# Flamingo gated block (cross-attention and top-2 of 8 experts) on one core: a first expert unit of fixed size, interleaved with the end of the attention phase

## The chip, the core and the metric

One Trainium2 chip, one of its cores. The metric is the device time of one launch in microseconds (us). The kernel before: 1912.84 us, median of 3 runs (1909.44 to 1914.32).

## What is computed

16 batches of 100 query rows of width 512 attend over 722 context rows each, in 16 heads of 32; then each of the 1600 rows goes through the two experts (of 8) that its router scores highest.

```python
x = x + tanh(g_xattn[0]) * xattn(layernorm(x), ctx, mask, W_q, b_q, W_k, b_k, W_v, b_v, W_o, b_o)
xf = layernorm(x).reshape(1600, 512)
logits = xf @ Wr + br                                  # 8 experts
thresh = top_k(logits, 2)[0][:, 1:2]
weights = softmax(where(logits >= thresh, logits, -inf))
h = gelu(einsum('td,edh->eth', xf, W1) + b1, approximate=False)   # 512 -> 2048
expert_out = einsum('eth,ehd->etd', h, W2) + b2                   # 2048 -> 512
x = x + tanh(g_ffn[0]) * einsum('etd,te->td', expert_out, weights)
```

The inputs are drawn with seed 0. Counting the choices of this reference on them gives, for experts 0 to 7: 571, 304, 703, 213, 591, 283, 181, 354 rows (3200 in all). Of expert 0's rows, 551 come from batches 0 to 14.

## The kernel before, in words

Every large product is made of three float32r products: a high and a low part of each operand, with low times low left out. The high part is a copy on ScalarE (ACT), the low part a subtraction on VectorE (DVE) or GpSimd (POOL).

**Attention phase** (`attention_phase`). One instruction stream per engine, written out by hand; semaphores tie them. The prologue (`tensor`, lines 597 to 617, and its counterparts in `scalar`, `vector` and `sync`) splits the key, value and query weights and makes batch 0's keys (4 units of 12 matmuls and then 3 value units of 12, for each half of the context) and its queries. The three weights are staged one after another in the tile `prob`: `load_w(n)` (L259) waits until DVE has made the low part of weight n-1 (semaphore `w_lo`). Then `iteration(b)` runs 16 times with four head groups g: scores of batch b, softmax, values, and beside them the projections of batch b+1 and the output, the layernorm and the routing of batch b-1. In the last iteration there is no next batch, so nothing is projected. In it ACT and POOL also split the first four of 16 weight tiles of expert 0 (`first_high` L1293, `first_low` L1300); a tile is 128 of the 2048 hidden columns of W1 and W2.

The routing of batch b-1 runs on DVE in the steps `gate` (L886), `gate_weights` (L895), `choices` (L903), `choose` (L912), `slots_of` (L918) and `keep_choices` (L926). POOL then scatters the batch's 100 rows twice with an indirect DMA into a table in DRAM, `expert_slots`, 2048 rows for each expert (`scatter` L1128). After the last iteration all this is done for batch 15 with nothing beside it, and then DVE works out from the eight counts the table of units (L1034 to L1069): for each unit its size in chunks of 128 rows (2 or 3), its first row and its expert. An expert's rows are cut into units of at most 384 rows, by `unit_sizes` (L82).

**Expert phase** (`expert_phase`). SyncE (SP) waits for `dispatched`, loads three chunks of `expert_slots` (L1324), waits for the table and then loads weights. TensorE (PE) transposes the rows (L1359), and then, for j from 0 to 15, `first(j)` (L1366, 12 matmuls of `size`*128 columns into `ph`, L1374), and from j = 2 on `second(j - 2)` (L1378, 3 matmuls of 512 columns for each chunk into `py`, L1386 to L1388). ACT applies Gelu (L1431) and makes the high part of the weights (L1416); DVE splits the hidden values (L1471, L1473); POOL makes the low part of the weights (L1536). When a unit is done, DVE adds the bias (L1482) and POOL stores its rows back (L1557). `over_units` (L1261) is a dynamic loop with branches on values that are read from the table; `by_size` (L1274) branches to the body for 2 or for 3 chunks. After the last unit the rows are gathered by their slot, weighted and added to the residual.

Buffers that limit the order: 4 raw pairs of weight tiles (`RAW`), 8 split tiles (`RING`), 3 banks `ph`, 4 split hidden tiles (`HRING`). Expert tiles 4 and up, `xr`, `xh`, `xl` and the like lie in SBUF over tiles of the attention phase, and the three `ph` banks and `py` lie over its PSUM tiles in the same way.

## Time and profile before

| what | us |
|---|---|
| median of 3 runs | 1912.84 |
| the profiled execution, its own time | 1911.13 |
| span of its trace | 1909.6 |
| PE busy (matmuls) | 1743.4 (91%) |
| POOL busy | 1060.3 (56%) |
| DVE busy | 983.4 (51%) |
| ACT busy | 853.9 (45%) |
| mean granted TensorE clock | 0.955 of full speed |

All times in rows are microseconds from the start of the span, if not marked ns. A row of a timeline gives start, duration, engine, line of the kernel, operation, output and inputs, shape and count; in square brackets the idle time of the engine before it and what released it. "issue" means that the profile shows nothing that it waited for. SPq, PEldq and so on are the instruction queues (sequencers) of the engines. In a table of busy time by stretch the columns are: stretch, its length, busy us (and count) of PE, PEld, DVE, ACT and POOL, granted clock, busy share of the DMA engines, GB/s. A row of durations has the least, the median and the longest in ns, then the first and last start. Matmul ends are modelled and overlap, so the distance between two starts is the time that one takes.

### The profile page before, as it was taken

Reading aid. Unit: us, or ns where it says so; the run is one execution under the profiler, and the core shown is the slowest. Engines: PE = TensorE matmul, PEld = TensorE weight load, DVE = VectorE, ACT = ScalarE, POOL = GpSimd, SP = SyncE. Lnnn points to the kernel's source line nnn. Section 1 sums busy time; section 2 is a strip of 40 time slices with the busy share of each in tenths; the row PEclk is TensorE's granted clock in tenths of the full one; section 3 lists DMA queues with packets and bytes.
Section 4 is the critical chain, followed back from the end, with each engine's and each line's share of the span. In section 5 each row is a group of like instructions: output and inputs, shape, how many; then the busy total and the mean of one; then the engine's idle time right before and its main releaser. Section 6 shows DMA issues by size and latency. Waiting matters only on the chain.

```text
span 1909.6 us, 37631 instructions
## 1 busy us (share of the span) xinstructions
PE 1743.4 (91%) x13506; PEld 1427.8 (75%) x13507; DVE 983.4 (51%) x2157; ACT 853.9 (45%) x1485; POOL 1060.3 (56%) x787
## 2 busy tenths in 40 slices
PE   5999999999999999999999863999999999999990
PEld 5777777777777777777777642989999899898880
DVE  3556676666666657666666653243323342433425
ACT  3455445454544544545554440454434453544420
POOL 2345555555555555555555352567465585766764
PEclk9999999999999999999999855999999999999995
DMA  6222222123123222312312203355344364544545
GB/s 202 80 62 66 74 70 95 44 69 104 36 78 95 73 67 69 95 45 69 104 35 80 102 18 131 128 172 197 126 148 153 118 212 159 187 159 149 195 120 179
DMA packets 103422, 208.37 MB, mean 109 GB/s; under 512 B 11344, under 2 KB 62224, under 8 KB 102652
## 3 DMA queue, kind: packets, MB, share of 16 engines
q1 hardware_dynamic: 90364, 173.96, 28.2%
q0 software_dynamic: 10880, 28.34, 4.8%
q10 hardware_dynamic: 2048, 4.33, 0.7%
q8 instruction: 84, 1.38, 0.3%
q14 instruction: 46, 0.38, 0.1%
HBM read 149.03 MB, written 57.54 MB: 108 GB/s over the span
## 4 chain that ended last, share of the span: by engine, by line
PE 77%; DVE 8%; issue 7%; ACT 5%; DMA 2%; POOL 1%; DVEq 0%; POOLq 0%; ACTq 0%; SPq 0%
PE ph L1374 17%; PE py L1387 6%; PE py L1386 6%; PE py L1388 6%; PE psc L474 5%; PE po L489 4%; PE pa L364 4%; PE pa L372 3%; PE pt L509 3%; PE pa L365 3%; PE pa L366 3%; PE pa L374 3%; PE pa L373 3%; PE pm L474 2%; PE pt L422 2%
## 5 line engine op out<-in xcount | busy, mean ns | idle before, releaser
L1536 POOL TENSOR_TENSOR wl<-wraw,wh 128x1024 fp32r<-128x1024 f32 x172 | 409.0, 2399 | 171.4 <-ACT wh L1416 166.9
L688 ACT ACTIVATE prob<-prob,mkey 122x400 f32<-122x400 f32 x384 | 218.1, 620 | 206.9 <-DVE prob L816 206.5
L1471 DVE CAST hh<-ph 128x384 fp32r<-128x384 f32 x176 | 98.2, 558 | 408.5 <-ACT ph L1431 408.5
L1087 POOL TENSOR_TENSOR acc<-prob 122x800 f32<-122x800 f32 x64 | 121.6, 1900 | 317.9 <-ACT prob L688 317.9
L1374 PE MATMUL ph<-xh,wh 128*128 128x384 f32 (+1 forms) x704 | 224.6, 319 | 12.4 <-issue 12.4
L1431 ACT ACTIVATE ph<-ph,b 128x384 f32<-128x384 f32 x176 | 97.6, 554 | 302.2 <-PE ph L1374 302.1
L1374 PE MATMUL ph<-xh,wl 128*128 128x384 f32 (+1 forms) x704 | 224.3, 319 | 0.0
L1374 PE MATMUL ph<-xl,wh 128*128 128x384 f32 (+1 forms) x704 | 223.8, 318 | 0.0
L816 DVE TENSOR_TENSOR prob<-psc,shift 122x400 f32<-122x400 f32 x256 | 134.5, 567 | 157.9 <-PE po L489 150.0
L364 PE MATMUL pa<-ch,wkh 128*128 128x366 f32 x512 | 190.9, 373 | 25.9 <-DVE onesr L998 13.5
L834 DVE CUSTOM_DVE_ANT_0 junk<-pm,mrow 100x732 bf16<-100x732 f32 x128 | 117.9, 921 | 150.4 <-PE psc L447 125.7
L1386 PE MATMUL py<-wh,hh 128*128 128x512 f32 x464 | 183.5, 395 | 2.6 <-DVE hl L1473 2.6
L1387 PE MATMUL py<-wl,hh 128*128 128x512 f32 x464 | 182.9, 394 | 0.0
L1388 PE MATMUL py<-wh,hl 128*128 128x512 f32 x464 | 182.7, 394 | 0.0
L1416 ACT ACTIVATE wh<-wraw 128x1024 fp32r<-128x1024 f32 x172 | 178.6, 1050 | 0.0
L365 PE MATMUL pa<-cl,wkh 128*128 128x366 f32 x512 | 170.7, 333 | 0.0
L366 PE MATMUL pa<-ch,wkl 128*128 128x366 f32 x512 | 169.9, 332 | 0.0
L699 ACT ACTIVATE diag<-ident,mx 100x100 fp32r<-100x100 f32 x256 | 93.5, 376 | 163.9 <-DVE mx L834 162.4
L372 PE MATMUL pa<-wvh,ch 128*122 128x512 f32 x384 | 161.8, 421 | 0.3 <-ACT vv L664 0.3
L374 PE MATMUL pa<-wvl,ch 128*122 128x512 f32 x384 | 151.4, 394 | 0.0
L373 PE MATMUL pa<-wvh,cl 128*122 128x512 f32 x384 | 151.0, 393 | 0.0
L1374 PEld LDWEIGHTS ph<-xh,wh 128*128 128x128 f32 x704 | 133.8, 190 | 21.3 <-issue 14.5
(183 smaller groups left out, 3939.9 us busy)
## 6 DMA issues: line engine op xcount, KB each, us to landing
wraw<-in_W SPq DMA_DIRECT2D x176, 512.0 KB, 4.5
expert_slots<-zero SPq DMA_DIRECT2D x32, 1024.0 KB, 9.7
craw<-in_ctx SPq DMA_DIRECT2D x16, 732.0 KB, 5.7
craw<-in_ctx SPq DMA_DIRECT2D x16, 712.0 KB, 5.4
xr<-expert_slots SPq DMA_DIRECT2D x10, 768.0 KB
expert_slots<-y POOLq DMA_DIRECT2D x7, 768.0 KB, 4.0
xn<-in_x SPq DMA_DIRECT2D x16, 200.0 KB
x<-in_x SPq DMA_DIRECT2D x16, 200.0 KB
```

The source lines that it names most:

```text
L364: pe.matmul(o, wh, ch[half][:, c, :], start=(c == 0), stop=False)
L365: pe.matmul(o, wh, cl[half][:, c, :], start=False, stop=False)
L366: last = pe.matmul(o, wl, ch[half][:, c, :], start=False, stop=(c == DC - 1))
L372: pe.matmul(o, xh, wvh[:, c, :], start=(c == 0), stop=False)
L373: pe.matmul(o, xl, wvh[:, c, :], start=False, stop=False)
L374: last = pe.matmul(o, xh, wvl[:, c, :], start=False, stop=(c == DC - 1))
L688: act.activation(prob[0:KT, t, :], prob[0:KT, t, :], ACT.Exp, bias=mkey[:, bass.ds(NT * b + t, 1)], scale=SCALE).then_inc(p_ready, 1)
L1374: last = pe.matmul(ph[j % PH][:, 0:cols], w, x[:, c, 0:cols], start=(k == 0), stop=(k == 3 * DC - 1))
L1386: pe.matmul(py[:, s, :], h_h, wh[j % RING][:, 1, :], start=a, stop=False)
L1387: pe.matmul(py[:, s, :], h_h, wl[j % RING][:, 1, :], start=False, stop=False)
L1388: last = pe.matmul(py[:, s, :], h_l, wh[j % RING][:, 1, :], start=False, stop=b)
L1536: pool.tensor_tensor(wl[j % RING][:, :, :], wraw[(j // 2) % RAW][:, :, j % 2, :], f32(wh[j % RING][:, :, :]), ALU.subtract).then_inc(e_lo, 1)
```

## The change

1. Unit 0 is no longer read from the table. It is always 256 rows of expert 0, slots 0 to 255, which batches 0 to 14 have filled (if there are fewer, `fill_first` pads the count). Its code is written out without branches and interleaved with the end of the attention phase on all engines.
2. For that, in the last iteration `slots_of` and `keep_choices` of batch 14 move from group 3 to the end of group 2 on DVE, with three new small instructions behind them (`fill_first`), and POOL scatters batch 14 ahead of its sums in group 3. SP loads the 256 rows as soon as batch 14's rows are out (`row_out`).
3. The table has one unit per partition: chains of small DVE instructions on 40 partitions, then two products on PE (rank of a unit, number of units), two more DVE instructions, and three products that bring the picked values to one partition. The constants are loaded in the prologue.
4. POOL no longer waits for its stores and scatters before it goes on; the waits stand where the data is read.
5. Prologue: the value weight is staged in `vv[1]`, so it is loaded at once and split ahead of the constants; `ones` is written first, and PE runs 36 small matmuls on it; ACT interleaves its other steps with the copies of the projections.

The diff, cut to its core ("..." marks what is left out; the bodies of `first`, `second` and the like that move from inside `tensor`, `scalar`, `vector` and `gpsimd` to the level of `expert_phase` are the same but for `cols` and `columns(u)`, which are 256 for unit 0):

```diff
+FIRST = 2 * P
+SPARE = ROWS - FIRST
...
             def load_w(n, name):
-                wait(sp, w_lo, n)
-                sp.dma_start(flat[:, 0:DC * D], A[name].rearrange("p c n -> p (c n)")).then_inc(w_in[n], 16)
+                if n > 1:
+                    wait(sp, w_lo, n - 1 if n == 2 else n)
+                sp.dma_start(staged(n), A[name].rearrange("p c n -> p (c n)")).then_inc(w_in[n], 16)
...
             load_w(0, "wk")
             sp.dma_start(craw[:, :, 0:REAL[0]], A["ctx"][0, :, :, 0:REAL[0]]).then_inc(c_in, 16)
+            load_w(1, "wv")
...
-            load_w(1, "wv")
             load_w(2, "wq")
...
-            sp.wait_ge(pv_done, NG * (B - 1))
-            sp.dma_start(vv[0][0:NU, :, :].rearrange("p c n -> p (c n)")[:, 0:C_RANK + 1], A["units"]).then_inc(units_in, 16)
...
+            pe.wait_ge(setup_dve, 1)
+            for _ in range(36):
+                pe.matmul(po[0:LQ, 0:LQ], ones[:, 0:LQ], ones[:, 0:LQ], start=True, stop=True)
             pe.wait_ge(w_lo, 1)
...
             weigh_values(B - 1, NG * B - 1, 1, NG - 1)
+            unit0.transposes(pe, 0, (0, 1))
             sum_probs(NG * B - 1)
+            unit0.transposes(pe, 0, (2, 3))
             out_product(B, "epi", B - 1)
+            unit0.first(pe, 0, 0, FIRST)
+            unit0.first(pe, 0, 1, FIRST)
             gate_transposes(B, "epi", B - 1)
+            unit0.first(pe, 0, 2, FIRST)
             gate_product(B, "epi", B - 1)
+            unit0.second(pe, 0, 0, FIRST // P)
+            unit0.first(pe, 0, 3, FIRST)
             positions(B, "epi", B - 1)
+            unit0.second(pe, 0, 1, FIRST // P)
+            unit0.first(pe, 0, 4, FIRST)
+            unit0.second(pe, 0, 2, FIRST // P)
+            unit0.first(pe, 0, 5, FIRST)
+            pe.wait_ge(units_step, N_ACTIVE)
+            active = unit_active()
+            pe.matmul(pt[0:NU, P // 2:P // 2 + 1], tri[0:NU, 0:NU], active, start=True, stop=True)
+            pe.matmul(pt[0:1, P // 2 + 1:P // 2 + 2], ones[0:NU, 0:1], active, start=True, stop=True).then_inc(t_ready, 1)
+            unit0.second(pe, 0, 3, FIRST // P)
+            unit0.first(pe, 0, 6, FIRST)
+            pe.wait_ge(units_step, N_PICK)
...
@@ scalar: prologue, then the end of the attention phase
             split_ctx(0, 0)
+            split_weight(1, wvh)
             act.wait_ge(const_in, 16 * NCONST)
             act.activation(tg[:, :], gx[:, :], ACT.Tanh).then_inc(setup_act, 1)
-            split_weight(1, wvh)
+            unit(0, 0, 0, 0)
+            unit(0, 0, 1, 0)
             mask_row(0, 0)
-            for k in range(UK):
-                unit(0, 0, k, 0)
+            unit(0, 0, 2, 0)
             ln1_apply(0)
+            unit(0, 0, 3, 0)
             x_hi(0, "pro", 0)
             split_weight(2, wqh)
+            unit(0, 0, UK, 0)
             split_ctx(0, 1)
...
+            for c in range(DC):
+                unit0.x_high(act, 0, c)
+            unit0.gelu(act, 0, 0, 0)
+            unit0.high(act, 0, 4)
             ln2_apply(B - 1)
+            unit0.gelu(act, 0, 0, 1)
             gate_copy(B, "epi", B - 1)
+            unit0.high(act, 0, 5)
+            unit0.gelu(act, 0, 0, 2)
+            unit0.high(act, 0, 6)
             gate_exps(B - 1)
...
@@ vector: last iteration, then the end of the attention phase
+                    if g == 2 and not more:
+                        slots_of(chosen, b - 1)
+                        keep_choices(b - 1)
+                        fill_first()
...
+            unit0.x_low(dve, 0, 0)
+            unit0.x_low(dve, 0, 1)
             normalise(NG * B - 1, NG - 1)
+            unit0.x_low(dve, 0, 2)
+            unit0.x_low(dve, 0, 3)
             residual(B, "epi", B - 1)
             ln2_stats(B - 1)
+            unit0.split_h(dve, 0, 0)
+            unit0.split_h(dve, 0, 1)
             gate(B, "epi", B - 1)
+            unit0.split_h(dve, 0, 2)
             gate_weights(B - 1)
             chosen = choices(B, "epi", B - 1)
             choose(chosen)
             slots_of(chosen, B - 1)
             keep_choices(B - 1)
...
+            s = sizes_of_units()
+            unit0.split_h(dve, 0, 3)
+            pick_units(s)
+            unit0.split_h(dve, 0, 4)
...
@@ gpsimd: last iteration, then the end of the attention phase
+                    if g == 3 and not more:
+                        scatter(b - 1)
                     sum_tiles(G)
...
             power2(B - 1)
             store_rows(B - 1)
+            unit0.low(pool, 0, 4)
+            unit0.low(pool, 0, 5)
+            unit0.low(pool, 0, 6)
             scatter(B - 1)
+            unit0.low(pool, 0, 7)
+            unit0.low(pool, 0, 8)
             pool.wait_ge(tie_known, 1)
...
-            pool.wait_ge(row_out, 32 * B)
-            pool.wait_ge(x1_out, 16 * B)
-            pool.wait_ge(xn2_out, 16 * B)
...
@@ expert_phase: sync, tensor, vector, gpsimd
-            sp.wait_ge(dispatched, 1)
-            for k in range(NS):
-                sp.dma_start(xr[:, k, :], A["slots"][k * P:(k + 1) * P, :]).then_inc(xr_in, 16)
+            sp.wait_ge(A["row_out"], 32 * (B - 1))
+            sp.dma_start(xr[:, 0, :], A["slots"][0:P, :]).then_inc(xr_in, 16)
+            sp.dma_start(xr[:, 1, :], A["slots"][P:2 * P, :]).then_inc(xr_in, 16 * (NS - 1))
+            for q in range(RAW, PAIRS):
+                load_weights(0, 0, q)
             sp.wait_ge(table_ready, 1)
+            sp.wait_ge(dispatched, 1)
+            sp.wait_ge(A["row_out"], 32 * B)
+            sp.wait_ge(xt_ready, DC)
+            load_rows(entry(sp, T_ROW, 0, E * ROWS - SLOTS))
...
+            second(pe, 0, 4, FIRST // P)
+            for j in range(7, NJ):
+                first(pe, 0, j, FIRST)
+                second(pe, 0, j - 2, FIRST // P)
+            transposes(pe, 1, (0, 1), NS)
+            second(pe, 0, NJ - 2, FIRST // P)
+            transposes(pe, 1, (2, 3), NS)
+            second(pe, 0, NJ - 1, FIRST // P)
             over_units(pe, lambda n, size: by_size(pe, n, size, body))
...
+            for j in range(9, NJ):
+                low(pool, 0, j)
+            for j in range(AHEAD):
+                low(pool, 1, j)
+            pool.wait_ge(y_copied, C_YC + 1)
+            store(tie * SPARE, FIRST // P)
             over_units(pool, unit)
```

## Rows read from the trace of the kernel before

**Rows 1.** The page: busy tenths of PE and granted clock in 40 slices.

```profile
PE   5999999999999999999999863999999999999990
PEclk9999999999999999999999855999999999999995
```

**Rows 2.** Busy time by stretch: end of attention, then the first three units.

```profile
1146.40:1190.40 44.00, 12.49 (x50) 7.14 (x50) 16.05 (x56) 3.58 (x7) 11.37 (x13) 0.58 0.42 141
1190.40:1261.50 71.10, 71.08 (x351) 64.75 (x352) 19.89 (x36) 27.35 (x37) 38.15 (x16) 0.96 0.40 131
1261.50:1308.60 47.10, 46.56 (x299) 41.79 (x297) 21.64 (x37) 27.23 (x37) 38.77 (x17) 1.00 0.57 191
1308.60:1377.40 68.80, 68.62 (x350) 62.29 (x351) 21.67 (x38) 27.26 (x37) 38.87 (x17) 1.00 0.46 155
```

**Rows 3.** The matmuls of `first`, by form, over the whole trace.

```profile
L1374 PE MATMUL ph<-xh,wh x704: 277/334/682, 1190.4 to 1855.1; 128*128 128x384 f32 x112, 128*128 128x256 f32 x64
```

**Rows 4.** Timeline of the end of the attention phase and the start of the experts.

```profile
1134.57 0.22 DVE L915 TENSOR_TENSOR sk<-sk,sel 100x64 f32<-100x64 f32 x1
...
1135.84 2.36 POOL L1303 TENSOR_TENSOR wl<-wraw,wh 128x1024 fp32r<-128x1024 f32 x1 [2.34 <-ACT wh L1298]
1135.90 1.06 DVE L816 TENSOR_TENSOR prob<-psc,shift 122x400 f32<-122x400 f32 x2 [1.11 <-PE psc L474]
...
1146.41 0.56 PE L499 MATMUL po<-acc,ones 122*32 122x100 f32 x8 [2.70 <-POOL acc L1089]
...
1148.25 5.25 PE L509 MATMUL pt<-wo,ot 128*100 128x512 f32 x8 [1.27 <-DVE ot L841]
...
1161.72 0.22 DVE L893 TENSOR_SCALAR sel<-lg,m 100x8 f32<-100x8 f32 x1
...
1171.91 0.07 DVE L1065 DVE_READ_ACCUMULATOR2_ANT unit_v<- 40x1 f32 x1
...
1172.46 1.30 SPq L1324 DMA_DIRECT2D xr<-expert_slots  x3
...
1178.64 1.54 PE L1359 MATMUL ptx<-ident,xr 128*128 128x128 f32 x6 [0.59 <-DVE xl L1462]
...
1190.41 0.68 PE L1374 MATMUL ph<-xh,wh 128*128 128x384 f32 x1 [10.23 <-issue]
```

**Rows 5.** Line 1276, the branch to the body for 3 chunks.

```profile
L1276 PEldq COMPARE_BRANCH  x11: 71/208/7341, 1182.6 to 1794.2; - x11
```

**Rows 6.** Timeline of the prologue.

```profile
9.71 3.62 POOL L1093 TENSOR_TENSOR cl<-craw,ch 128x1464 fp32r<-128x1464 f32 x1 [8.36 <-ACT ch L650]
...
10.24 0.35 SPq L262 DMA_DIRECT2D prob<-in_wv  x1
...
10.44 2.98 DVE L998 CAST onesr<-ones 100x128 fp32r<-100x128 f32 x1
...
13.48 0.64 PE L364 MATMUL pa<-ch,wkh 128*128 128x366 f32 x1 [13.48 <-DVE onesr L998]
...
18.19 1.91 ACT L643 ACTIVATE wvh<-prob 128x2048 fp32r<-128x2048 f32 x1 [5.63 <-DMA prob<-in_wv]
...
23.93 1.11 DVE L826 SCALAR_TENSOR_TENSOR kl<-pa,bk,kh 128x366 fp32r<-128x366 f32 x2 [0.17 <-DVE mv L855]
...
24.59 0.44 PE L364 MATMUL pa<-ch,wkh 128*128 128x366 f32 x1 [4.71 <-DVE kl L826]
...
43.35 0.33 PE L364 MATMUL pa<-ch,wkh 128*128 128x366 f32 x1
```

**Rows 7.** Timeline of iteration 14: POOL's second sum and DVE's slots.

```profile
1076.24 1.91 POOL L1088 TENSOR_TENSOR acc<-acc,prob 122x800 f32<-122x800 f32 x1
...
1076.47 1.77 DVE L919 TENSOR_TENSOR skv<-sk,slot 100x64 f32<-100x64 f32 x1
```

**Rows 8.** The page: POOL's low parts of the weights, all units.

```profile
L1536 POOL TENSOR_TENSOR wl<-wraw,wh 128x1024 fp32r<-128x1024 f32 x172 | 409.0, 2399 | 171.4 <-ACT wh L1416 166.9
```

**Rows 9.** Line 1431: ACT's table loads for Gelu.

```profile
L1431 ACT ACT_TABLE_LOAD x11: 1283/1283/1283, 1194.8 to 1797.4; - x11
```

407 lines of the change are left out of this document (234 added, 173 removed).

## The prediction

> **What bounds the kernel now.** I read the page first: over 40 slices PE is at nine tenths or more except in slices 25 and 26, where it falls to 8 and 6 tenths and the granted clock with it, and in the last slice [rows 1]. A change that leaves PE's products as they are can win only in such holes. The table by stretch shows the hole: in the 44.0 us between attention's last sum and the first unit PE is busy 12.5 us, at a clock of 0.58; in the units behind it, it is busy for nearly all of the time [rows 2]. The unit of 2 chunks takes 47.1 us, that of 3 takes 68.8, and the first one 71.1, at clock 0.96 instead of 1.00. PE therefore bounds the units and a serial chain bounds the hole.
>
> Does the change alter PE's work? The forms of `first` give 112/16 = 7 units of 3 chunks and 64/16 = 4 of 2 [rows 3]. Expert 0 has 571 rows, 5 chunks, cut 3 + 2, which fits the first two stretches of rows 2. After the change it has 256 fixed rows (551 are there from batches 0 to 14, so no padding) and 315 left, one unit of 3 chunks. There are still 11 units and 29 chunks; only the order changes to 2, 3. PE's work is the same, and one unit of 2 can move into the hole.
>
> The timeline shows what the hole is made of [rows 4]: sum at 1146.41, out product 1148.25 to 1153.5, then layernorm, router, slots and the table of units in small DVE steps until unit_v at 1171.98, then the load of rows at 1172.46, the transposes until 1180.2, and 10.2 us that the profile calls issue before the first product at 1190.41. Of these, 7.34 us are a single branch of PE's queue; the ten later executions of that branch take about 0.07 to 0.2 us [rows 5]. I read the long one as code that was not there yet.
>
> The prologue has two more holes [rows 6]: PE starts at 13.48, and after two key units it waits until 24.59 for DVE's low part of the keys, which stands behind the value weight. That weight was requested only at 10.24 (its staging tile was taken until then) and split from 18.19.
>
> **The end of attention, step by step.** Let X be the time from 1146.41 (in the old trace's time) to the first product of the first unit that comes from the table. It was 44.0. Removed from behind it are a unit of 2 chunks (47.1) and the slow start of the first unit of 3 (71.1 - 68.8 = 2.3) [rows 2]. The change of the time is X - 44.0 - 47.1 - 2.3 = X - 93.4.
>
> *Moved DVE steps.* Eleven small DVE instructions (four of slots_of, four of keep_choices, three new) now stand between choose (end 1134.79) and the subtraction of the scores (1135.90) [rows 4]. At 0.25 each that is 2.75, less 1.1 idle: 1.6 us on the path. But POOL's subtraction for the weights runs from 1135.84 to 1138.20 in just this place. In iteration 14 the slot product with two SBUF inputs, normally 0.22, took 1.77: it began inside a POOL sum that ended at 1078.15 and ended at 1078.24 [rows 7]. So I take the product of keep_choices as held until 1138.2, the rest behind it, and the scores at 1139.1: 3.2 us late. Bounds 1.6 and 3.2; I take 3.2. The same steps leave group 3, where they ended behind the last scores and cost nothing.
> The row shows a hold, and the Trainium skill has a rule for it (SBUF — State Buffer, "SBUF: two separate sides"): a DVE instruction with two SBUF inputs or in a two-port mode and a POOL instruction lock a shared port pair, and the later one is blocked for the other's whole duration. The trace agrees in rows 7; by a bandwidth that is merely shared this term would be 1.6.
>
> *Loading the rows.* POOL's scatter of batch 14 comes ahead of its sums, so the rows should be loaded by about 1148. The four transposes stand ahead of the sum of the probabilities in PE's queue, but that sum waits for POOL until about 1149.6 anyway. I cost them at 0.5; every us that the rows land later than 1149 would be one on the path. The out product (5.25) then ends at about 1156.6, 10.2 into X.
>
> *Two products beside the layernorm.* first(0) and first(1) fill PE while DVE and POOL make the statistics. Ahead of ln2_apply, ACT now has a table load of 1.28, a Gelu and a high part of 1.05: about 0.4 later than needed. first(2) stands ahead of the router's product: 1.0. DVE splits two tiles before the router's chain: 0.4. sel, which was done 8.4 after the out product, comes 9.0 after it.
> *The router and slots beside POOL's subtractions.* POOL now runs low(4), low(5) and low(6) back to back, at 2.40 each [rows 8], from about 1162.4 to 1169.6. sel reads SBUF and would be held to the end of one: +1.7; the exponential needs ACT's table changed back, 1.28 [rows 9]; the weighted sum is held until 1169.6. From there the old chain of 3.1 gives the slots at 1172.7, 26.3 into X.
> *The table by partition.* 13 links replace the 16 larger ones; at 0.2 each they take 2.7 with keep_choices' rest ahead of them (0.6), so about 1176. low(7) and low(8) start behind the scatter at about 1175.7; between none and two of the last links are held by them, 0 to 5 us. I take 2.5 and some 0.4 of slack: 32.5 into X. After that come the two small products, the split of tile 3 (0.8), second(3) and first(6) (2.8) and the picks; second(4) starts at 36.0.
> ACT's tables load in 1283 ns each [rows 9]. The skill's figure for a change of set (ScalarE: Activation LUTs, "What ACT_TABLE_LOAD costs") adds a drain to make 2.66 us; by it X would be up to 1.4 longer, and no row here shows a drain ahead of a load.
>
> *The rest of unit 0.* The unit of 2 has 32 halves (16 first, 16 second) and two pairs of transposes of 1.54 each [rows 4]: (47.1 - 3.1)/32 = 1.38 a half. From second(4) on there are 9 firsts and 12 seconds, 21 x 1.38 = 29.0, plus 3.1. POOL needs 2.40 for each tile against 2.76 on PE, ACT about 1.5, so both keep up; the weights' loads ran at this pace in the old unit of 2. I add 2.3 once for a low clock, and for the first branch into the table's bodies, which now meets the same fetch at another time, 3.0 (bounds 0.2 and 7.3 [rows 5]; the load of the DMA engines at that place is lighter, so I go below the middle).
> X = 36.0 + 29.0 + 3.1 + 2.3 + 3.0 = 73.4, and the change is -20.0 us. Nothing changes in the later units or in the gather, where the added wait on x1_out is long satisfied. b2's loads stand later, behind tile 9, but its first reader is the end of unit 0, over 10 us on.
>
> **The prologue.** The value weight is requested third, lands at about 11.2 and is split by ACT by 13.1; DVE is held in onesr until 13.42, the end of POOL's subtraction, as now [rows 6], then takes 2.3 for the low part. Key low parts come at 17.5 instead of 23.93, so unit 2 starts at about 18.2 instead of 24.59: 6.4. Units 2 and 3 then run at the higher clock, near 2.0 each: 1.9 more. The query weight and the second half of the context come early enough, so the second half's keys, at 43.35 now [rows 6], start at about 34. The context load for batch 1 then bounds ACT for about 1 us: in all -8.5. PE's start stays at 13.4, since POOL's low part of the context ends at 13.33; the 36 small products may raise the clock before it, but the keys wait for DVE at 17.5 either way, so they bring at most 1. Bounds -6 and -10.5.
>
> **Sum:** -20.0 - 8.5 = -28.5. The profiled execution took 1911.13 (span 1909.6), 1.7 below the median; against it the changed kernel would take 1882.6, and against the median of 1912.84, 1884.3. I give 1884.
>
> **Rivals.**
> *The hole is filled completely.* The holds don't fall where I put them and the branch costs nothing. Then PE is bound by its own work: 8.6 to the end of the out product, 32 halves 44.2, transposes 3.1, the router's small products about 4: X = 60. Change -33.4 - 10 = -43, time 1870. For it: DVE and ACT have much idle time there. Against it: the out product, layernorm and router are a chain, and PE's queue is in order.
> *The holds dominate.* DVE gets one two-input instruction in for each POOL subtraction: sel waits one longer (2.4), the links 2.5 more, the branch costs its 7.3 (4.3 more), and the prologue gives 6: 1884 + 11.7 = 1896. For it: rows 7, and POOL's subtractions are back to back. Against it: POOL has only five of them there, and its scatter waits for DVE.
> *The clock stays low, and it is slower.* In the hole PE was granted 0.58 with gaps between short bursts [rows 2]. If its clock stays at 1.2 GHz through the interleaved unit, a half costs 2.76. Two thirds of the gain are gone with 14 such halves, all of it with 28.5/1.38 = 21, and with all 32 the time is 1884 + 44 - 2.3 = 1926. Against it: behind the hole the clock came back early in the first unit, 0.96 over its 71.1 us [rows 2].
> *It doesn't do what it says.* If the fixed 256 rows made the rest need another unit, 47.1 would be added: 1931. The counts exclude that for these inputs.
>
> **Chances.** Forecast 0.50; hole filled 0.17; holds 0.24; clock low 0.05 (one part in five of it only as far as no change); another unit 0.01; something in between that ends within the bound, 0.03. A measurement of this kernel can tell about 0.3%, 5.7 us, from no change. So faster 0.91, same 0.04, slower 0.05. The range reaches from the filled hole to the holds with some clock loss: 1870 to 1901; the forecast's own range is 1877 to 1891.
>
> **What would show it.** The granted clock and PE's busy share between 1130 and 1220; scores in the last group late by 3; sel and the units' links of 1 to 2.4 us instead of 0.2; a fixed unit that ends some 65 to 68 us after the old trace's 1146; the first table unit 20 us earlier; the branch of line 1276 at 0.2 or at 7; the second half's keys at 34. The prediction is wrong if the transposes wait for the rows and so hold the sum of the probabilities, or if iterations 0 to 14 change their length.

## The result, and the profile after

The changed kernel took 1885.81 us (median of 4 runs, 1882.46 to 1887.76); the kernel before took 1909.44, 1912.84 and 1914.32 us, and once 2186.89 us, a run far outside the others that no ratio here uses. The ratio is 0.9855, with a 95% interval of 0.9836 to 0.9874. The profiled execution took 1885.03 us with a span of 1883.5. The forecast was 1884 (1870 to 1901). Its total was right and several of its terms were not, so the stages come first. The page, busy tenths of PE and granted clock in 40 slices:

```profile
PE   8999999999999999999999867899999999999990
PEclk9999999999999999999999967999999999999995
```

In [rows 1] the dip lies in slices 23 to 25 (8, 6 and 3 tenths of PE, 8, 5 and 5 of the clock). Now it begins in slice 23 too and is one slice longer (8, 6, 7 and 8), but it is less deep, and the clock falls in two slices only; the last slice is the same. The table by stretch of the kernel after (from the sixth column on: granted clock, DMA share, GB/s), from the last group's scores to the second table unit:

```profile
1129.50:1165.00 35.50, 28.48 (x178) 21.86 (x178) 16.66 (x54) 17.17 (x25) 19.87 (x16) 0.71 0.36 122
1165.00:1171.00 6.00, 0.56 (x5) 0.44 (x5) 5.89 (x6) 0.31 (x1) 4.86 (x3) 0.69 0.57 180
1171.00:1207.00 36.00, 35.76 (x216) 31.43 (x216) 13.37 (x35) 15.94 (x24) 26.65 (x12) 0.96 0.67 240
1207.00:1212.50 5.50, 0.00 (x0) 0.00 (x0) 1.02 (x1) 0.00 (x0) 0.81 (x1) 0.92 0.71 262
1212.50:1283.80 71.30, 71.28 (x350) 64.94 (x351) 19.89 (x36) 26.14 (x36) 38.16 (x16) 0.96 0.39 130
```

PE was busy 12.5 of 44.0 us in the old hole [rows 2]. Now, behind a stretch of 35.5 us in which PE is idle for 7.0, two small holes are left: 6.0 us in which VectorE is "busy" for 5.89 us with six instructions, and 5.5 us in which no compute engine does much. What PE waited for, from 1119 to 1213:

```profile
PE pt L664 <- DVE unit_v L1016: 6.1, 1, 6.1
PE ph L1405 <- issue: 5.8, 1, 5.8
PE psc L490 <- DVE prob L862: 2.9, 1, 2.9
```

The stages of the two profiled executions, cut where VectorE's queue is released for the first subtraction of scores of iterations 0 and 15 (0.1 us before it starts), at the second product of the choices in iteration 15 (1134.57 in [rows 4], 1121.31 now), and at the first product of the first unit from the table (1190.41 and 1212.52):

| stage | before | after | change |
|---|---|---|---|
| to iteration 0 | 66.36 | 60.09 | -6.3 |
| iterations 0 to 14 | 1022.22 | 1015.54 | -6.7 |
| iteration 15, to the choices | 45.99 | 45.68 | -0.3 |
| to the first product from the table, less the unit moved ahead of it (47.1) and the slow start (2.3) | 105.2 | 91.2 | -14.0 |
| the rest | | | +1.2 |
| span | 1909.6 | 1883.5 | -26.1 |

(105.2 is 55.84 + 47.1 + 2.3, 91.2 is 1212.52 - 1121.31.) The forecast had -8.5, 0, 0, -20.0 and 0.

"The rest" holds a term that the forecast had taken away. The first unit from the table took 71.0 us from its first product to that of the next unit (70.8 in the kernel before), and the next ones of 3 chunks 68.2. So the slow start, 2.3 in the sum, did not go with the hole: PE is idle ahead of that unit as before, and the granted clock is at the lower level until 1218.4, 5.9 us into it (5.4 us before). The remaining -1.5 is made of small differences in the later units and at the end of the kernel.

**The end, after.** Timeline of the kernel after; in brackets is the idle time before an instruction and what ended it:

```profile
1122.60 2.35 POOL L1379 TENSOR_TENSOR wl<-wraw,wh 128x1024 fp32r<-128x1024 f32 x1 [2.35 <-ACT wh L1374]
1122.61 2.35 DVE L976 CAST idx<-idf 100x2 int32<-100x2 f32 x1
...
1126.04 1.06 DVE L862 TENSOR_TENSOR prob<-psc,shift 122x400 f32<-122x400 f32 x2
...
1138.61 6.02 PE L525 MATMUL pt<-wo,ot 128*100 128x512 f32 x8 [0.23 <-DVE ot L887]
...
1150.35 7.04 POOL L1465 TENSOR_TENSOR wl<-wraw,wh 128x1024 fp32r<-128x1024 f32 x3
...
1153.83 3.59 DVE L939 TENSOR_SCALAR sel<-lg,m 100x8 f32<-100x8 f32 x1
...
1161.94 0.22 DVE L981 TENSOR_REDUCE w_all<-skv 100x8 f32<-100x64 f32 x1
...
1164.72 5.16 DVE L1016 TENSOR_TENSOR unit_v<-prob 40x1 f32<-40x1 f32 x1
...
1169.94 0.29 PE L664 MATMUL pt<-prob,tri 40*40 40x1 f32 x2 [6.08 <-DVE unit_v L1016]
...
1212.52 0.68 PE L1405 MATMUL ph<-xh,wh 128*128 128x384 f32 x1 [5.77 <-issue]
```

The three VectorE instructions of 2.35, 3.59 and 5.16 us work on 2, 8 and 1 elements a partition and take 0.14 to 0.22 us where nothing holds them. The first begins with a subtraction of GpSimd and ends with it. The second begins inside a run of three (7.04 us, each 2.36) and ends at 1157.42, the end of the whole run at 1157.39: the boundary between two of them, at about 1155.05, did not let it in. The third begins while GpSimd still writes the scatter's descriptors and ends at 1169.88, behind the two subtractions that follow (to 1169.86).

**The prologue, after.** Timeline of SyncE's issues, ScalarE and PE:

```profile
2.22 0.60 SPq L281 DMA_DIRECT2D vv<-in_wv  x1
...
7.61 0.30 SPq L334 DMA_DIRECT2D mkey<-in_mkey  x1
7.96 2.33 SPq L334 DMA_DIRECT2D units<-in_units  x1
10.33 0.33 SPq L335 DMA_DIRECT2D br<-in_br  x1
...
11.48 0.43 SPq L338 DMA_DIRECT2D gx<-in_gf  x1
```
```profile
10.68 1.91 ACT L678 ACTIVATE wvh<-vv 128x2048 fp32r<-128x2048 f32 x1 [1.22 <-DMA vv<-in_wv]
15.12 0.20 ACT L803 ACTIVATE tg<-gx 128x2 f32<-128x2 f32 x1 [2.53 <-DMA gx<-in_gf]
```
```profile
2.00 8.79 PE L615 MATMUL po<-ones 128*100 128x100 f32 x72 [2.00 <-DVE ones L1088]
15.19 0.65 PE L380 MATMUL pa<-ch,wkh 128*128 128x366 f32 x1 [4.39 <-DMA gx<-in_gf]
```

The value weights are there at 10.7 (forecast 11.2). But the last constant is late: one issue took 2.33 us, and PE starts at 15.19 instead of 13.48 [rows 6].

### The profile page after: what moved, and what is told of

Read it like the earlier page. It is cut to its first block, busy times and chain, and to the rows that moved or that the text cites. A ratio compares the mean times of both kernels' runs of the same rounds, so it can differ in the third digit from the quotient of the medians.

```text
span 1883.5 us, 37415 instructions
## 1 busy us (share of the span) xinstructions
PE 1745.4 (93%) x13578; PEld 1429.9 (76%) x13579; DVE 984.9 (52%) x2158; ACT 842.9 (45%) x1477; POOL 1060.9 (56%) x787
## 4 chain that ended last, share of the span: by engine, by line
PE 77%; DVE 9%; issue 6%; ACT 4%; DMA 2%; POOL 1%; SPq 1%; POOLq 0%; DVEq 0%; ACTq 0%
PE ph L1405 17%; PE py L1418 6%; PE py L1419 6%; PE py L1417 6%; PE psc L490 4%; PE po L505 4%; PE pa L380 4%; PE pa L388 3%; PE pt L525 3%; PE pa L381 3%; PE pa L382 3%; PE pa L390 3%; PE pa L389 3%; PE pt L438 2%; PE pm L490 2%
## 5 line engine op out<-in xcount | busy, mean ns | idle before, releaser
L1455 DVE CAST hh<-ph 128x384 fp32r<-128x384 f32 (+1 forms) x176 | 96.0, 546 | 396.9 <-ACT ph L1434 396.4
L1434 ACT ACTIVATE ph<-ph,b 128x384 f32<-128x384 f32 (+1 forms) x176 | 96.0, 545 | 370.9 <-PE ph L1405 370.9
```

## The experiments

Twelve kernels ran. Times vary by 4 to 12 us between runs of one kernel, so each run is read by its stages as well, one profile each. The kernel before was run 11 times beside each group: its median was 1909.26 for e1 to e4, 1910.33 for e5 to e7, and 1910.93 for e9 to e11. The kernel after was not run again beside them. "Fixed unit" is the time from the choices of iteration 15 (as above) to the first write of VectorE's sums over the experts' outputs (just behind the last product of the fixed unit). Six profiles with the same code there (after, e1, e2, e3, e5, e10) gave 84.3 to 85.5, so differences of about 1 us tell nothing.

| run | start of iteration 0 | iterations 0 to 14 | fixed unit | median us | ratio to before, 95% |
|---|---|---|---|---|---|
| after | 60.09 | 1015.5 | 85.5 | 1885.8 | 0.9836 to 0.9874 |
| e1 old prologue | 67.32 | 1018.8 | 84.3 | 1893.6 | 0.9895 to 0.9928 |
| e2 no small products | 60.47 | 1018.6 | 84.3 | 1886.6 | 0.9861 to 0.9898 |
| e3 constants of the units later | 59.19 | 1018.5 | 85.3 | 1887.2 | 0.9868 to 0.9902 |
| e4 lows wait for the sizes | 60.13 | 1019.5 | 79.8 | 1881.8 | 0.9827 to 0.9870 |
| e5 value weights later | 66.24 | 1015.7 | 85.4 | 1891.5 | 0.9889 to 0.9918 |
| e6 early splits | 60.55 | 1018.8 | 84.8 | 1886.1 | 0.9852 to 0.9893 |
| e7 scatter first | 59.70 | 1018.5 | 83.3 | 1884.9 | 0.9854 to 0.9889 |
| e9 before, new prologue | 59.27 | 1018.7 | | 1902.6 | 0.9938 to 0.9969 |
| e10 value weights later, orders moved | 60.86 | 1016.7 | 85.4 | 1885.3 | 0.9859 to 0.9890 |
| e11 five edits | 59.60 | 1019.5 | 73.7 | 1873.7 | 0.9789 to 0.9818 |
| before, three profiles (e8, e12) | 66.36, 67.06, 67.12 | 1022.2, 1021.6, 1019.4 | | | |

**e1 and e9: the two halves.** e1 is the kernel after with the old prologue, e9 the kernel before with the new one:

```diff
 e1
-            load_w(1, "wv")
             for dst, src in ((ident, ...
...
             load_mask(0)
+            load_w(1, "wv")
...
-            for _ in range(36):
-                pe.matmul(po[0:LQ, 0:LQ], ones[:, 0:LQ], ones[:, 0:LQ], start=True, stop=True)
```

> The kernel after with the prologue of the kernel before (one staging buffer, the value weights loaded after the mask, ScalarE's old order, no small matmuls, the unit constants loaded later); the rest of the change stays. Theory A (the new prologue is worth what iteration 0 started earlier, 6.2 us, and no more): iteration 0 starts 6 us later than in the kernel after, the stretch of iterations 0 to 14 keeps its length within 2 us, time 1891.8 us, ratio to the kernel after 1.0032. Rival B (the 7 us that iterations 0 to 14 lost as a whole hang on how the prologue sets them off): they come back too, time 1899 us. Rival C (the prologue is swallowed by the first iterations' own waits): time within 1.5 us of the kernel after.

> The kernel before with the new prologue alone (own buffer for the value weights, loaded third, ScalarE's new order, the small matmuls); the end of the attention phase and the table stay as they were. Theory A (the parts add up: 6.2 us from the prologue, the rest from the end): iteration 0 starts at 60.1 us within 0.6, time 6 us under the kernel before, 1904.3 us where that is 1910.3, and from the last scores to the first product of the first unit nothing changes. On the 3 us by which iterations 12 to 14 were longer in both profiles of the kernel before than in those of the kernel after: Rival B (they hang on the prologue's timing): iterations 0 to 14 take 1018.6 us as with the whole change, time 1901 us. Rival C (they hang on the rest of the change): they take 1021 to 1022 us, with the low clock setting in before iteration 15 begins.

Iteration 0 starts 7.2 us later in e1 than in after, and 7.1 us earlier in e9 than in the first profile of before. The times moved by 7.8 us (e1 against after) and 8.3 us (e9 against its neighbour, 1910.93). So the prologue is worth 7 to 8 us whether or not the end is changed, and the end is worth the other 16: 1893.63 against 1909.26. The halves add up to 24. Theory A held on the times of both (1893.6 against 1891.8 forecast, 1902.6 against 1904.3), and rival C of e1 fell. Neither time is only what its name says: iterations 0 to 14 took 1018.8 us in e1, 3.3 more than in after, where theory A allowed 2, and 1018.7 in e9, as its rival B had it. But rival B's reason, the new prologue, is excluded by e1, which has the old one and the same length. What sets this length is told under e8 and e12.

**e2: the small products do nothing here.**

```diff
-            for _ in range(36):
-                pe.matmul(po[0:LQ, 0:LQ], ones[:, 0:LQ], ones[:, 0:LQ], start=True, stop=True)
```

> The kernel after without the 36 small matmuls at its start. Theory A (TensorE stands idle for 4.4 us behind them, and its granted clock is low from 13.6 to 20.4 us all the same): iteration 0 starts within 0.5 us of where it does now, time 1885.8 us within 1.5. Rival B (without them the low clock lasts longer): the first key products run at the low clock to about 25 us and iteration 0 starts 3 us later, time 1888.8 us.

0.4 us later at iteration 0, and the same time. The first key product took 0.65 us with and without them. In the kernel after PE stood still for 4.4 us behind them, and its clock was at the lower level from 13.6 to 20.4; in e2 the products go from 0.51 to 0.33 us at 20.2. In e10, where the gap behind the small products was 3.5 us, the first key product took 0.41 us and the clock stayed at the upper level to 25.6; whether they are worth something there was not run.

**e3, e5 and e10: what delayed the constants.**

```diff
 e3
-                             (wr, A["wr"]), (mkey8, A["mkey"]), (units, A["units"])):
+                             (wr, A["wr"]), (mkey8, A["mkey"])):
...
             load_res(0)
+            sp.dma_start(units[:, :], A["units"]).then_inc(units_in, 16)
```

> The kernel after with the load of the unit constants taken out of the constants that the first products wait for, and issued after the first residual rows. Theory A (its issue took 2.33 us in the queue, and the prologue waits for the last constant): ScalarE's tanh moves from 15.1 to about 13.4 us, the first key product follows it, iteration 0 starts 1.7 us earlier, time 1884.1 us. Rival B (the first units are set by the split of the key weights and the low clock): the tanh moves, iteration 0 doesn't, time 1885.8 us. Rival C (the prologue's idle gap behind the small matmuls shrinks, so that the clock stays high): 3 us or more earlier, time 1882.5 us.

A miss that showed the cause. The load of the unit constants was gone and the next one behind took its place. SyncE's issues in e3:

```profile
7.71 0.30 SPq L335 DMA_DIRECT2D mkey<-in_mkey  x1
8.05 2.51 SPq L336 DMA_DIRECT2D br<-in_br  x1
10.61 0.34 SPq L337 DMA_DIRECT2D gbo<-in_bo  x1
```

So the tanh came at 14.99, not 13.4. Whichever load stands there (the bias of the router in e9 too, 2.50 us) is held until 10.3 to 10.6, about when the value weights have landed. e5 issues the value weights where the kernel before did, still into their own buffer:

```diff
-            load_w(1, "wv")
             for dst, src in ((ident, ...
...
             load_mask(0)
+            load_w(1, "wv")
             load_w(2, "wq")
```

> The kernel after with the load of the value weights issued where the kernel before issued it, behind the mask's row, but into its own buffer and without a wait. Theory A (this load, issued third, fills the queues, so that one of the small constants behind it takes 2.3 to 2.7 us to issue, whichever it is, and the prologue waits for the last constant): no issue of a constant takes over 1.3 us, the tanh moves from 15.1 to between 12.7 and 13.5 us, the first key product with it, the idle gap behind the small matmuls falls to 2 to 3 us, iteration 0 starts 1.5 to 2.5 us earlier, time 1883.8 us if all else stays. Rival B (the split of the value weights is now late and the value products wait for it): iteration 0 starts no earlier, or later by 1 us. Rival C (the first units are set by the low clock): the tanh moves and iteration 0 moves by under 0.7 us.

Its issues, and ScalarE:

```profile
6.85 1.06 SPq L333 DMA_DIRECT2D units<-in_units  x1
7.96 0.33 SPq L334 DMA_DIRECT2D br<-in_br  x1
```
```profile
18.89 1.91 ACT L678 ACTIVATE wvh<-vv 128x2048 fp32r<-128x2048 f32 x1 [9.44 <-DMA vv<-in_wv]
20.71 0.19 ACT L803 ACTIVATE tg<-gx 128x2 f32<-128x2 f32 x1
```

Theory A was right about the queue (no issue of a constant over 1.1 us, PE starts at 13.44) and wrong about the rest: ScalarE's split stands ahead of the tanh and the first keys in its order, so everything behind it waited 9.44 us for the load, and iteration 0 started 6.2 us later. I had left that order out. e10 mends it, on VectorE as on ScalarE:

```diff
             split_ctx(0, 0)
-            split_weight(1, wvh)
             act.wait_ge(const_in, 16 * NCONST)
...
             unit(0, 0, 1, 0)
+            split_weight(1, wvh)
             mask_row(0, 0)
```

> The kernel with the late load of the value weights once more, but ScalarE's split of them moved behind its first two key units and VectorE's behind the first two lows of the keys, so that nothing waits for the load. Theory A (the load in third place costs 1.7 us of constants, and the 6 us that were lost came from ScalarE standing in its own order before a load that landed at 18.9 us): the tanh at 12.7 to 13.5 us, no gap of TensorE of over 1 us before the value products, iteration 0 starts between 57.6 and 58.9 us, time 1884 us. Rival B (the split of 2 us on either engine now delays the key units): iteration 0 starts at 60 to 62 us, time 1886 to 1888 us.

The tanh comes at 13.09 and PE's first product at 13.55, 1.6 us earlier than after, but iteration 0 starts at 60.86, 0.8 later. Rival B: ScalarE's split of the value weights (19.48 to 21.4) now stands ahead of its layernorm, and PE waited 1.49 us for that before the transposes. Even so these came 2.4 us earlier than in after (23.31 against 25.67); what the rest lost came behind them, with a stretch of low clock on busy PE between 25.6 and 29.0, where after had its own earlier, partly beside idle time. With the same prologue e11 starts iteration 0 at 59.60. Earlier constants are therefore worth nothing that these profiles can tell.

**e4: the wait for the sizes.**

```diff
             scatter(B - 1)
+            pool.wait_ge(units_step, N_ACTIVE)
             unit0.low(pool, 0, 7)
             unit0.low(pool, 0, 8)
```

> The kernel after with one wait more on GpSimd: the lows of tiles 7 and 8 of the first unit begin only when VectorE has written the last size of the units. Theory A (the last link of the sizes was held for 5.16 us by GpSimd's run over the scatter's descriptors and these lows, and TensorE waited 6.1 us for it): the link takes 0.2 us, the product behind it starts 4.6 us earlier, the lows start where they did, time 1881.2 us. Rival B (the descriptors alone hold it): it still takes 1 to 5 us, gain 0 to 1 us, time 1885.3 us. Rival C (the hold moves to the next short operation of VectorE, the split of hidden tile 3 or the picks, which TensorE waits for as well): gain 1 to 2 us, time 1884.3 us.

Timeline of e4:

```profile
1168.07 0.14 DVE L1016 TENSOR_TENSOR unit_v<-prob 40x1 f32<-40x1 f32 x1
...
1168.54 4.73 POOL L1466 TENSOR_TENSOR wl<-wraw,wh 128x1024 fp32r<-128x1024 f32 x2
...
1169.28 4.04 DVE L1026 SCALAR_TENSOR_TENSOR prob<-units,prob 40x40 f32<-40x40 f32 x1
```

The link takes 0.14 instead of 5.16 us and the fixed unit ends 5.7 us sooner. Theory A on the time (1881.8 against 1881.2 forecast). Rival C was right that the hold moves on, though not on its cost: VectorE's step for the picks is now held for 4.04 us, again to the end of a run of two. It cost little, since second(3) and first(6) fill PE behind it. The descriptors alone (1167.51 to 1168.54) did not hold the link. In the kernel after it began 0.46 us before the recorded start of the lows and was held all the same; these were queued right behind the descriptors there, and spans on GpSimd are rough, so whether the descriptors had a part in it stays open.

**e6: the splits of tiles 4 to 6 ahead.**

```diff
 POOL
+            unit0.low(pool, 0, 4)
+            unit0.low(pool, 0, 5)
+            unit0.low(pool, 0, 6)
             power2(B - 1)
             store_rows(B - 1)
-            unit0.low(pool, 0, 4)
-            unit0.low(pool, 0, 5)
-            unit0.low(pool, 0, 6)
             scatter(B - 1)
```

(and ScalarE's `high` of the same tiles behind its last `first_high`.)

> The kernel after with the splits of tiles 4 to 6 of the first unit moved ahead: ScalarE's highs behind its last high of the attention phase, GpSimd's lows right behind the bias of the last residual instead of behind the stores of the rows. Theory A (the comparison that gives the choice was held for 3.59 us by these lows): it takes 0.2 us, ScalarE's exponential and TensorE's positions come 3.4 us earlier, and since the chain over the sizes sets the end, the first product of the first table unit comes 3.4 us earlier, time 1882.4 us. Rival B (the lows now hold the statistics of the last residual, which read only SBUF): these take up to 1.5 us more, gain 2 us, time 1883.8 us. Rival C (the hold on the sizes' last link or the picks absorbs it: it is held till the same end of GpSimd's lows): gain under 1 us, time 1885.3 us.

Timeline of e6:

```profile
1143.31 7.01 POOL L1465 TENSOR_TENSOR wl<-wraw,wh 128x1024 fp32r<-128x1024 f32 x3
...
1148.90 0.69 DVE L929 BATCH_NORM_STATS2 st<-x 100x6 f32<-100x512 f32 x1
...
1157.63 0.22 DVE L939 TENSOR_SCALAR sel<-lg,m 100x8 f32<-100x8 f32 x1
...
1161.29 0.26 PE L546 MATMUL pt<-sel,tri 100*100 100x8 f32 x2
...
1167.18 5.15 DVE L1016 TENSOR_TENSOR unit_v<-prob 40x1 f32<-40x1 f32 x1
```

The comparison is free (0.22), and the fixed unit ends 0.6 us sooner, not 3.4; that is within what profiles of the same code differ by. B is excluded: the statistics, with one input from SBUF, took 0.69 beside the lows, as long as ever. The gain is C's size, and the sizes' last link is held as before (5.15), but what had used up the gain ahead of it was a reason that no theory had: PE's order. The products of the positions were ready to run at 1157.9 and stood behind second(0) and first(3) until 1161.29. In the kernel after, the hold of the comparison hid that.

**e7: the scatter ahead of the low.**

```diff
-                    if g == 3 and not more:
-                        scatter(b - 1)
                     sum_tiles(G)
...
+                    if g == 2 and not more:
+                        scatter(b - 1)
                     if not more:
                         A["first_low"](pool, g)
```

> The kernel after with GpSimd's scatter of the last batch but one issued ahead of the low of tile 2 in the last iteration, instead of at the start of its last group. Theory A (the cast of the slot numbers was held for 2.35 us by that low, and the shifted scores stand behind it on VectorE): the cast takes 0.2 us, the last group's scores begin 2 us earlier and the attention phase ends 2 us earlier, time 1883.8 us. Rival B (the low now runs beside the shifted scores or the reciprocal and holds these): gain under 0.7 us, time 1885.5 us. The rows of expert 0 come 2 us earlier in either case; if the first transposes were what the attention phase waited for, the gain shows there and not in the scores.

The cast takes 0.17 us, and the scores follow VectorE's step L944 of the router's weights by 4.1 instead of 6.3 us; the fixed unit ends 2.1 us sooner. Theory A; the median moved by 0.9, inside its scatter.

**e11: five edits together.** They are e10's load and orders, e6's early splits, e7's scatter, the positions placed ahead of first(3) on PE, and a wait for the picks instead of e4's wait for the sizes. The last two:

```diff
             unit0.second(pe, 0, 0, FIRST // P)
+            positions(B, "epi", B - 1)
             unit0.first(pe, 0, 3, FIRST)
-            positions(B, "epi", B - 1)
...
             scatter(B - 1)
+            pool.wait_ge(units_step, N_PICK)
             unit0.low(pool, 0, 7)
```

> The kernel after with five edits: the late load of the value weights with the orders that go with it; the splits of tiles 4 to 6 ahead; the products of the positions placed ahead of the first product of tile 3 (in the run with early splits they stood behind it for 3.4 us after the choice was there); the lows of tiles 7 and 8 begin when the units are picked; the scatter ahead of the low of tile 2. Theory A (the holds and the orders were each worth what they cost in the profile and add up: about 1.5, 2.5, 5 and 2 us): time 1874.5 us, the comparison, the sizes' last link and the picks each under 0.3 us. Rival B (the later lows are now what tile 7 of the first unit waits for): 3 us of it are given back, time 1878 us. Rival C (the chain of gelu and products of the first unit on ScalarE and TensorE becomes the bound, whatever VectorE does): no gain beyond the 5 us of the lows, time 1880 us.

1873.69 us (1871.34 to 1877.54), ratio 0.9804 (0.9789 to 0.9818): 12 us faster than the kernel after, 37 faster than before. The fixed unit ends 11.8 us sooner, and its start of iteration 0 and its iterations are no better than those of after, so the gain is all in the end. Theory A (1874.5). What PE waited for in e11, from 1123 to 1204:

```profile
PE po L505 <- ACT prob L723: 2.7, 1, 2.7
PE pt L532 <- ACT xn L745: 2.7, 1, 2.7
PE po L515 <- POOL acc L1164: 1.0, 1, 1.0
PE psc L490 <- DVE prob L862: 0.7, 1, 0.7
```

The wait for the sizes is gone, and no wait on a held instruction is left; the branch, 6.3 us, lies behind this stretch as before. In its pieces: 2.1 (e7), 5.7 (e4) and 0.6 (e6) make 8.4, each within about 1 us; the other 3.4 came with the positions placed ahead and with picks that are no longer held. These two were not run apart.

**e8 and e12: the iterations.**

> The kernel before, unchanged, for another profile of it. Theory A (how many of the 15 iterations hold a stretch of low clock, 1.6 us each, differs from run to run, and the kernel after is no different in it): iterations 0 to 14 take between 1017 and 1023 us here, with 6 to 8 low stretches of 3.4 us, and the start of iteration 0 is again at 66.4 us within 0.5. Rival B (the change itself makes these iterations 3 to 4 us shorter): they take 1022 us again within 0.7.

> The kernel before, unchanged, for a third profile. Its iterations 0 to 14 took 1022.2 and 1021.6 us in two profiles; in all profiles with the whole change or one half of it they took 1015.5 to 1019.5 us. Theory A (the 3 us are the luck of the run, since neither the new prologue alone nor the rest of the change alone keeps them): one in three such profiles or more lies under 1020 us, and this may be it. Rival B (something that both halves have in common takes them away): 1021 to 1022.5 us again, with a low stretch of the clock in iteration 13 and another that begins 3 to 6 us before iteration 15.

Two single runs of before, 1913.54 and 1909.44 us (another run beside e12 took 1905.69). Iterations 0 to 14 took 1021.6 and 1019.4 us in them, after 1022.2 in the first. The eleven profiles with all or half of the change took 1015.5 to 1019.5. So e12 excludes its rival B, and e8 did not decide between its two. The table by stretch of the kernel after, iterations 2 and 3:

```profile
191.70:259.10 67.40, 64.61 (x621) 49.38 (x617) 44.13 (x105) 34.05 (x67) 37.17 (x36) 1.00 0.24 74
259.10:328.00 68.90, 66.14 (x619) 50.84 (x617) 44.15 (x105) 34.05 (x67) 38.48 (x37) 0.98 0.23 73
```

The work is the same; iteration 3 has one stretch of 3.4 us at the lower clock and is 1.5 us longer. This holds for all iterations. The time that the granted clock spent at the lower level between the starts of iterations 0 and 15, summed over each trace, puts all 14 profiles in one order:

| at the lower clock, us | iterations 0 to 14, us | profiles |
|---|---|---|
| 17.1 | 1015.5, 1015.7 | after, e5 |
| 19.2 | 1016.7 | e10 |
| 23.9 | 1018.5 to 1018.8 | e1, e2, e3, e6, e7, e9 |
| 25.5 to 26.1 | 1019.4 to 1019.5 | e11, e4, before (e12) |
| 30.7, 32.3 | 1021.6, 1022.2 | before (e8), before (first) |

Each us at the lower clock costs 0.43 us, and no profile lies more than 0.2 us off that line, with the old code or the new. So the whole 6.7 us are the clock's: the iterations themselves are neither shorter nor longer. Some 3 us of them are the low count of one profile of after (six of eleven had 23.9). Whether the change has a part in how much low clock falls there stays open: the three profiles of before had more than most, partly since a stretch set in 4 to 6 us ahead of iteration 15 in all three, but e12 had no more than e4 and e11.

## Why the prediction was right, and where it was not

**The sum was right, with errors that cancel.** By medians the change is 23 to 27 us (e1 and e9 give 16 + 8; the first comparison gave 27) against a forecast of 28.5. Part of the hit is the starting point: the forecast subtracts from 1912.84, a median of 3 runs, and 11 runs of the same kernel had medians of 1909.3 to 1910.9, from which the same sum would have given 1881 to 1882. In the profile it is -6.3 (prologue), -7.0 (iterations), -14.0 (end) and +1.2 (rest), where the forecast had -8.5, 0, -20.0 and 0: the clock's luck in the iterations made up for the end. With the low clock that six of the eleven profiles had, that execution would have taken about 1888, still inside the forecast's own range.

**The end, term by term** (X, from the old sum at 1146.41; times of after shifted by 13.25):

| step | forecast | measured | why |
|---|---|---|---|
| scores late by | 3.2 | 3.4 | right, with the hold on the cast and not on the product behind it |
| end of the out product | 10.2 | 11.5 | the product took 6.02 instead of 5.25, more of it at the lower clock; the forecast's 0.5 for the transposes is missing in its own 10.2 |
| slots and weights | 26.3 | 29.0 | the comparison was held 3.4 us longer than its 0.2, forecast 1.7; GpSimd's run ended 1.0 later |
| last link of the sizes | 32.5 | 36.7 | held for 5.16, forecast 2.5 for all holds |
| second(4) | 36.0 | 42.5 | second(3) and the start of first(6) ran at the lower clock (until 1174.1) and took 4.5 instead of 2.8; their order behind the link |
| end of the fixed unit | 70.4 | 73.6 | 31.1 us, forecast 34.4: the terms of 3.1 for the transposes and 2.3 for the clock were too much by 3.3 |
| first product from the table | 73.4 | 79.4 | PE idle for 5.8 us around the branch, forecast 3.0 |

The step that failed is "sel reads SBUF and would be held to the end of one". It was read from [rows 7], where the held product got in after one sum. Among GpSimd's lows it is otherwise: sel, the last link and in e4 the picks were each held to the end of the run, 3.59, 5.16 and 4.04 us. The prediction did have the weighted sum held to the end of the same run; with sel held that long too, the exponential, the positions and a split came behind the run instead of beside it. Where sel began in the first of the three lows, it passed two boundaries: 4.83 to 4.85 us in e1 to e5. Timeline of e2:

```profile
1151.66 7.05 POOL L1463 TENSOR_TENSOR wl<-wraw,wh 128x1024 fp32r<-128x1024 f32 x3
1153.91 4.84 DVE L937 TENSOR_SCALAR sel<-lg,m 100x8 f32<-100x8 f32 x1
```

What makes the difference to rows 7 is not shown. GpSimd's sums wait for one another, with gaps of 0.08 us, and its lows follow without a gap. But in iteration 14 of every profile a last sum and the addition of the bias follow without a gap as well, and there VectorE's instruction was let in between them. Timeline of after:

```profile
1067.68 1.03 POOL L1162 TENSOR_TENSOR acc<-acc 122x400 f32<-122x400 f32 x1
1067.97 0.77 DVE L969 TENSOR_SCALAR gone<-rankv,cum 100x8 f32<-100x8 f32 x1
1068.67 1.28 POOL L1191 TENSOR_TENSOR x<-x,gbo 100x512 f32<-100x512 f32 x1
```

It ends at 1068.74, with the sum (1068.71) and not with the addition (1069.95).

The rule of the Trainium skill (SBUF — State Buffer, "SBUF: two separate sides") names which VectorE instructions contend with GpSimd, those with two inputs from SBUF or in a two-port mode, and the traces agree: the statistics, with one input, ran free beside the lows in e6, and so did the splits of the hidden tiles, which read PSUM. It says that whichever starts first has the ports for its whole instruction and the other is blocked; among the lows a blocked one stayed blocked through the next instructions too.

The rival "the holds dominate" had this mechanism: 2.4 more for the comparison, 2.5 for the links and 4.3 for the branch, which makes X 82.6. Measured were 1.7, 2.7 and 2.8 more, and the fixed unit gave 3.3 back. The measured 79.4 is nearer to the rival than to the forecast. "The hole is filled completely" fell, and so did the clock that stays low: it was 0.71 between 1129.5 and 1165, but 0.96 through the fixed unit from 1171 on. The count of units and chunks came out as forecast.

Three smaller slips of the prediction: the dip of [rows 1] lies in slices 23 to 25, not 25 and 26; its sign "65 to 68 us" for the end of the fixed unit does not fit its own sum, 70.4; and the 2.3 of slow start were not saved, so that the change of the end is rather X - 91 than X - 93.4. ACT's table loads took 1.28 us each, with the next instruction right behind (1157.78, then the Gelu at 1159.07), so X is not 1.4 longer for them. The transposes did wait for the rows, for 1.93 us, until 1135.57; but the sum of the probabilities behind them started at 1136.62, 0.3 us after GpSimd's last sum had ended, so this sign of being wrong cost at most 0.3 us.

**The branch** was priced between 0.2 and 7.3 and taken at 3.0. In the kernel after it stands on line 1352:

```profile
L1352 PEldq COMPARE_BRANCH  x10: 71/210/3867, 1208.1 to 1766.6; - x10
```

The branch itself became cheaper: 3.87 us, and 3.7 to 5.5 in the other profiles with the fixed unit, where the kernel before has 7.34, 6.00 and 6.34 in its three profiles and 6.49 in e9. Its end in the sum is off because PE is idle for longer than the branch: 5.8 us in all (5.5 to 7.3 in the others), as it had been idle for 10.23 around the 7.34. The 1.9 us beside the branch are a term that the prediction put at nothing. Why the first branch is long, and why it got shorter, no run shows.

**The prologue** brought 6.3 in the profile and 7 to 8 by e1 and e9, forecast 8.5 with bounds of 6 and 10.5. The third key unit was to start at 18.2 instead of 24.59 and starts at 21.64. Half of the 3.4 us that are missing were never there: [rows 6] give PE 4.71 us of idle time before that unit, and the sum took 6.4 from it. The other half is PE's start (15.19, below). The higher clock then gave 1.8 of the 1.9 that were forecast, and 1.36 came from a wait for ScalarE's layernorm that is gone. The second half's keys start at 37.18 (43.35 before, forecast 34). "PE's start stays at 13.4" was wrong: a large load issued third holds back the small ones behind it, a queue that the prediction moved the load past without counting. e10, with the earlier start, was no faster at iteration 0.

**Iterations 0 to 14** were taken as unchanged. The prediction named a change of their length as what would prove it wrong. They did change by 6.7 us in the pair of profiles, all of it with the granted clock; the work in them did not.

## What to carry to other kernels

A small VectorE instruction with two SBUF inputs (or a copy or comparison from SBUF) that shares its time with back-to-back GpSimd instructions can be held to the end of GpSimd's whole run, not of one instruction, as it was wherever it met a run of lows here (3.4 to 5.2 us): if others wait for it, let GpSimd wait for it too (e4: one wait, 4.5 to 5.7 us against the profiles with the old code) or put the run where VectorE reads PSUM. When one wait is removed, look next at the order of the engine that was waiting: e5 and e6 lost their gains to the order of a queue (ScalarE's, PE's), which the removed wait had hidden in e6. And where a total comes out as forecast, compare it by stages all the same, and compare the granted clock of stages that should not have changed before giving a cause for their difference.

## What the runs showed that I had not expected

- A load of 1 MB issued third makes one of the small loads behind it take 2.3 to 2.7 us to issue, the 14th in the queue whatever it is (after, e2, e3). Without it the longest takes 1.1 to 1.3 us (before, e1, e5, e10).
- A VectorE instruction blocked by GpSimd's lows did not get in at the boundary between two of them: 3.39 to 4.85 us for the comparison in eight profiles, 5.15 to 5.20 for the last link in eight, 4.04 for the picks in e4. Between a sum and the bias in iteration 14 one did get in (0.77 us), and what makes the difference is open.
- Stretches of lower clock of 3.4 us, each 1.5 us of time, fall on some of the iterations, which all do the same work. Their number differs from run to run and makes the 6.7 us by which iterations 0 to 14 differ between the 14 profiles. The part from the last unit's first product to the end of the kernel differs by as much, 112.4 to 119.0 us; its cause was not looked for.
